# First LayerNorm statistics of two images by identity products on TensorE

**Profiler page.** How to read it: one execution, slowest core, us unless ns; L and a number is a source line. 1 busy time by engine, 2 the same in 40 slices (tenths; PEclk the granted TensorE clock), 3 DMA queues, 4 the chain that set the end, 5 groups by cost and what they waited for, 6 DMA issues and landing times.

```text
span 368.7 us, 6780 instructions
## 1 busy us (share of the span) xinstructions
PE 231.7 (63%) x2452; PEld 194.9 (53%) x2452; DVE 273.5 (74%) x731; ACT 137.3 (37%) x464; POOL 188.2 (51%) x170
## 2 busy tenths in 40 slices
PE   0081889100588875877774564786877998999500
PEld 0071778000577774767664554685875766666200
DVE  0099773799788887974776967776897998988660
ACT  0111222100122322226571634229976665566300
POOL 1005070477777777777777777300008146938700
PEclk9999999755599998799596969699999999999955
DMA  9989993136993333333336363432069830000297
GB/s 134 171 297 160 184 238 84 43 110 155 297 301 106 108 104 100 100 100 103 100 101 153 104 159 101 115 59 60 12 140 229 193 62 0 3 1 2 57 214 184
DMA packets 60416, 45.58 MB, mean 124 GB/s; under 512 B 37920, under 2 KB 54176, under 8 KB 60000
## 3 DMA queue, kind: packets, MB, share of 16 engines
q1 hardware_dynamic: 52064, 25.94, 33.5%
q0 software_dynamic: 6144, 16.79, 15.0%
q10 hardware_dynamic: 2176, 2.43, 3.7%
HBM read 28.49 MB, written 16.65 MB: 122 GB/s over the span
## 4 chain that ended last, share of the span: by engine, by line
DVE 42%; PE 33%; POOL 8%; issue 7%; DMA 5%; ACTq 1%; ACT 1%; DVEq 0%
PE ps_q L882 9%; POOL ring L446 8%; DVE bn L636 5%; PE ps_t L882 5%; DMA bc1c<-in_bc 4%; DVE ring L742 3%; PE ps_t L979 3%; PE ps_t L941 3%; DVE bns L797 3%; DVE vpr L838 2%; DVE xn L742 2%; PE ps_s L1077 2%; DVE xn L777 2%; DVE qt L701 2%; DVE xn L688 2%
## 5 line engine op out<-in xcount | busy, mean ns | idle before, releaser
L446 POOL DMA_INDIRECT ring<-quads,idx x92 | 91.8, 998 | 40.6 <-issue 26.8
L534 ACT COPY xt<-ps_t 128x512 f32<-128x512 f32 (+1 forms) x80 | 40.0, 502 | 89.5 <-PE ps_t L941 83.6
L446 POOL DMA_INDIRECT xn<-quads,idx x36 | 35.9, 998 | 11.0 <-issue 10.7
L941 PE MATMUL ps_t<-kc,xn 128*128 128x128 f32 x100 | 19.1, 292 | 32.1 <-DVE xn L688 20.9
L882 PE MATMUL ps_q<-kvw,xt 128*128 128x128 f32 x256 | 38.6, 301 | 0.0
L882 PE MATMUL ps_q<-comb,xt 128*128 128x228 f32 x128 | 32.7, 382 | 8.1 <-DVE vpr L703 8.0
L882 PEld LDWEIGHTS ps_q<-kvw,xt 128*128 128x128 f32 x256 | 36.1, 218 | 0.1
L742 DVE TENSOR_TENSOR ring<-ring,wt 128x512 f32<-128x512 f32 x46 | 29.6, 685 | 4.0 <-DMA ring<-quads,idx 4.0
L941 PE MATMUL ps_t<-kc,ring 128*128 128x128 f32 x92 | 18.4, 335 | 22.1 <-DVE ring L746 21.9
L941 PEld LDWEIGHTS ps_t<-kc,xn 128*128 128x128 f32 x100 | 13.6, 151 | 34.5 <-DVE xn L688 21.1
L458 POOL TENSOR_TENSOR qt<-xr,st 128x1024 f32<-128x1024 f32 x4 | 9.3, 2362 | 43.4 <-DVE st L658 43.4
(11 more groups left out here) (198 smaller groups left out, 565.0 us busy)
## 6 DMA issues: line engine op xcount, KB each, us to landing
quads<-xn SPq DMA_DIRECT2D x12, 512.0 KB, 8.2
xr<-in_x SPq DMA_DIRECT2D x4, 1024.0 KB, 16.4
x_dram<-xr SPq DMA_DIRECT2D x16, 256.0 KB, 4.4
vpr<-in_rel_bias SPq DMA_DIRECT2D x1, 2048.0 KB, 7.9
vpr<-x_dram SPq DMA_DIRECT2D x8, 256.0 KB, 5.0
vpr<-x_dram SPq DMA_DIRECT2D x2, 1024.0 KB, 10.1
out<-vpr SPq DMA_DIRECT2D x16, 128.0 KB, 2.5
out<-vpr ACTq DMA_DIRECT2D x2, 1024.0 KB, 8.9
```

The costliest lines, as they stand in the source:

```text
L446: nc.gpsimd.indirect_dma_start(to[:, k].rearrange("p q f -> p (q f)"), None, quads[h].rearrange("(t c) f -> t (c f)", c=2), bass.IndirectO ...
L534: nc.scalar.copy(xt[:, n % 2, 0:k].rearrange("p k c -> p (k c)"), ps_t[:, t % 2, 0:k * P]).then_inc(t_free, 1)
L941: ins = nc.tensor.transpose(o[:, P * k:P * k + P], row, ident)
```

**Timings so far.**

| what | value |
|---|---|
| time, median of 3 runs | 369.41 us (369.32 to 370.62) |
| the profiled execution | 370.56 us, span 368.7 us |
| busy: TensorE, VectorE, ScalarE, GpSimd | 231.7, 273.5, 137.3, 188.2 us |
| granted TensorE clock, 0 to 66 us | 1.00 of full |
| first weight transposes on TensorE | 19.70 us |
| first 16 rows normalised by VectorE | 32.39 to 38.37 us (passes of 2.69 and 3.25) |
| GpSimd's passes over its 16 rows | 31.67 to 34.01, 34.08 to 37.28 us |
| the same VectorE pass without GpSimd at work | 1.21 us |
| first transposes of rows | 38.43 us |
| statistics of the second half, VectorE | from 70.58 us, 10.8 us of bn_stats |

**Reference program.**

```python
# x: (4, 64, 64, 64) float32; axes b, a, e, f, the last with stride 1
def _ln_c(v, eps=1e-06):                 # over axis 1 (a)
    m = jnp.mean(v, axis=1, keepdims=True)
    s = jnp.var(v, axis=1, keepdims=True)
    return (v - m) / jnp.sqrt(s + eps)

x = x + conv_attention(_ln_c(x), ...)    # 1x1 products, 5x5 conv -> offsets, bilinear
                                         # samples, scores, softmax, mix, output product
t = tokens(x)
t = t + recurrent_ffn(_ln_t(t), W, V, gamma, beta)
```

**Change tried.** x of the first two images is loaded in four parts of 16 rows. As a part lands, VectorE squares it, and TensorE multiplies x and the squares of it by the identity, 8 rows (512 columns) at a time, accumulating both in two PSUM banks. After the last part VectorE adds the 8 groups of 64 columns of each bank and forms mean and variance. The 32 + 32 bn_stats of the first half are gone. Centring W, its transpose and its copy move behind the positions of the first half. The second half keeps its bn_stats.

```diff
-    steps += [("bn1", 0), ("stats1", 0), ("norm1", 0, 0)]
+    steps += [("stats1", 0), ("norm1", 0, 0)]
...
-    steps += [("conv", 0), ("positions", 0), ("bn1", 1), ("stats1", 1)] + [("norm1", 1, c) for c in range(4)]
+    steps += [("conv", 0), ("positions", 0), ("centre_w",), ("bn1", 1), ("stats1", 1)] + [("norm1", 1, c) for c in range(4)]
...
+        sums = [ps_s[:, 0, :], ps_s[:, 1, :]]
+        squares = [xn[:, 0], qt2[:, TOKENS:].rearrange("p (a f) -> p a f", a=N)]
...
-            for b in range(2):
-                sp.dma_start(xr[N * b:N * b + N, 0], x[b].rearrange("a e f -> e a f")).then_inc(x_in[b], 16)
+            for c in range(4):
+                rows = slice(16 * c, 16 * c + 16)
+                for b in range(2):
+                    sp.dma_start(xr[N * b:N * b + N, 0, rows],
+                                 x[b, rows].rearrange("a e f -> e a f")).then_inc(x_part[c], 16)
...
             act.wait_ge(t_full, 2)
-            nc.scalar.copy(w_bd[:], ps_t[:, 1, 0:P])
             nc.scalar.copy(i50[:, N:QW], ps_t[0:N, 1, P:P + T50]).then_inc(t_free, 1)
...
+            def copy_w():
+                t = t_use["centre_w",]
+                act.wait_ge(t_full, t + 1)
+                nc.scalar.copy(w_bd[:], ps_t[:, t % 2, 0:P]).then_inc(t_free, 1)
...
+            def square(h, rows):
+                nc.vector.tensor_tensor(squares[h][:, rows], xr[:, h, rows], xr[:, h, rows], ALU.mult).then_inc(squared, 1)
+
+            def variance_of_sums(n):
+                m, d, v, q = st[:, n % 2, 0], st[:, n % 2, 1], st[:, n % 2, 2], st[:, n % 2, 3]
+                for k, (total, to) in enumerate(zip(sums, (m, v))):
+                    dve.wait_ge(sums_full, n // 2 * 2 + k + 1)
+                    ins = nc.vector.tensor_reduce(to, total.rearrange("p (a f) -> p f a", f=N), AX.X, ALU.add)
+                    ins.then_inc(sums_read, 1)
+                dve.wait_ge(sums_read, n // 2 * 2 + 2)
+                nc.vector.tensor_scalar(st[:, n % 2, 5], m, 1.0 / N, None, ALU.mult).then_inc(mean_ready, 1)
+                link(nc.vector.scalar_tensor_tensor(d, m, 1.0 / (N * N), m, ALU.mult, ALU.mult))
+                link(nc.vector.scalar_tensor_tensor(q, v, 1.0 / N, d, ALU.mult, ALU.subtract))
+                nc.vector.tensor_scalar(st[:, n % 2, 4], q, 0.0, (LN1_EPS, LN1_EPS, LN2_EPS, LN2_EPS)[n],
+                                        ALU.max, ALU.add).then_inc(var_ready, 1)
...
             def stats1(h):
                 if h == 0:
+                    for c in range(4):
+                        dve.wait_ge(x_part[c], 32)
+                        square(0, slice(16 * c, 16 * c + 16))
                     setup()
-                bn_half(h)
-                variance(h, h)
+                    variance_of_sums(0)
+                else:
+                    bn_half(h)
+                    variance(h, h)
                 inverse(h)
...
+            def add_rows(h, rows, k, first, last):
+                source = (xr[:, h], squares[h])[k]
+                for a in range(rows.start, rows.stop, 8):
+                    ins = nc.tensor.matmul(sums[k], ident, source[:, a:a + 8].rearrange("p a f -> p (a f)"),
+                                           start=(first and a == rows.start), stop=(last and a == rows.stop - 8))
+                if last:
+                    ins.then_inc(sums_full, 1)
+
+            pe.wait_ge(id_in, 16)
+            for c in range(4):
+                rows = slice(16 * c, 16 * c + 16)
+                pe.wait_ge(x_part[c], 32)
+                add_rows(0, rows, 0, c == 0, c == 3)
+                pe.wait_ge(squared, c + 1)
+                add_rows(0, rows, 1, c == 0, c == 3)
             pe.wait_ge(w_in, 16 * N_WEIGHTS)
...
-            pe.wait_ge(setup_dve, 5)
-            nc.tensor.transpose(s1[:, 0:P], w_raw[:], ident).then_inc(t_full, 1)
+            ins.then_inc(t_full, 1)
             s2 = slot(2)
+            pe.wait_ge(setup_dve, 3)
...
+            def turn_w():
+                o = slot(t_use["centre_w",])
+                pe.wait_ge(setup_dve, 5)
+                nc.tensor.transpose(o[:, 0:P], w_raw[:], ident).then_inc(t_full, 1)
```

More of the change, by code:

```diff
@@ L253, in metaformer_kernel @@
         wxf = kvt[:].rearrange("p (h c) -> p h c", h=2)
-        x_in = [sem(f"x_in{b}") for b in range(B)]
+        x_part = [sem(f"x_part{c}") for c in range(4)]
+        x_in = [sem(f"x_in{b}") for b in range(2)]
+        id_in = sem("id_in")
+        squared, sums_full, sums_read = sem("squared"), sem("sums_full"), sem("sums_read")
         w_in = sem("w_in")
@@ L310, in metaformer_kernel @@
         for step in STEPS:
-            if step[0] in ("rows", "conv", "values"):
+            if step[0] in ("rows", "conv", "values", "centre_w"):
                 t_use[step] = n_t
@@ L323, in metaformer_kernel @@
         FC = 8
-        N_WEIGHTS, N_LATE = 11, 7
+        N_WEIGHTS, N_LATE = 10, 7
+        sums = [ps_s[:, 0, :], ps_s[:, 1, :]]
+        squares = [xn[:, 0], qt2[:, TOKENS:].rearrange("p (a f) -> p a f", a=N)]
         def product_done(engine, g):
@@ L351, in _ @@
         def _(sp):
-            for b in range(2):
-                sp.dma_start(xr[N * b:N * b + N, 0], x[b].rearrange("a e f -> e a f")).then_inc(x_in[b], 16)
+            for c in range(4):
[3 more added lines that the diff above has]
+                                 x[b, rows].rearrange("a e f -> e a f")).then_inc(x_part[c], 16)
             sp.dma_start(wc1s, wc1.rearrange("o c y x -> o c (y x)")).then_inc(w_in, 16)
-            for s in range(2):
-                sp.wait_ge(x_in[s], 16)
+            for c in range(4):
+                sp.wait_ge(x_part[c], 32)
             sp.dma_start(kc[:, P:], consts[:, P:]).then_inc(late_in, 16)
@@ L360, in _ @@
             for s in range(2):
-                sp.dma_start(xr[N * s:N * s + N, 1], x[2 + s].rearrange("a e f -> e a f")).then_inc(x_in[2 + s], 16)
+                sp.dma_start(xr[N * s:N * s + N, 1], x[2 + s].rearrange("a e f -> e a f")).then_inc(x_in[s], 16)
             for h in range(2):
@@ L482, in deviation @@
                 nc.scalar.activation(st[:, n % 2, 6], st[:, n % 2, 4], ACT.Sqrt).then_inc(std_ready, 1)
+            act.dma_start(kc[:, 0:P], consts[:, 0:P]).then_inc(id_in, 16)
             loads = [
-                (kc[:, 0:P], consts[:, 0:P]), (wc2t[:], wc2.rearrange("t o -> o t")),
+                (wc2t[:], wc2.rearrange("t o -> o t")),
                 (wq2[:, 0, :], wq), (wq2[:, 1, :], wq),
@@ L580, in copy_probs @@
                                    ps_t[:, t % 2, :]).then_inc(t_free, 1)
-            part = {"rows": copy_rows, "project": copy_product, "conv": offsets, "values": copy_values, "exp0": lambda u: exponentials(u, 0), "exp1": lambda u: exponentials(u, 1),
+            part = {"rows": copy_rows, "centre_w": copy_w, "project": copy_product, "conv": offsets, "values": copy_values, "exp0": lambda u: exponentials(u, 0), "exp1": lambda u: exponentials(u, 1),
                     "turn": copy_probs, "stats1": lambda h: deviation(h) if h else None, "deviation2": lambda h: deviation(2 + h)}
@@ L627, in bn1 @@
                 for s in range(2):
-                    dve.wait_ge(x_in[2 * h + s], 16)
+                    dve.wait_ge(x_in[s], 16)
                 for f in range(N // 2):
@@ L661, in setup @@
             def setup():
+                dve.wait_ge(id_in, 16)
                 dve.wait_ge(w_in, 16 * N_WEIGHTS)
@@ L665, in setup, with centre_w @@
                 nc.vector.tensor_copy(bc1b, bc1c[:].to_broadcast([N, P])).then_inc(setup_dve, 1)
+            def centre_w():
                 dve.wait_ge(raw_in, 16 * 6)
@@ L799, in _ @@
             evacuate = {"a": q_evacuate, "k": kv_evacuate, "n": lambda g: None}
-            part = {"bn1": bn1, "bn2": bn2, "stats1": stats1, "norm1": norm1, "positions": positions, "sample": sample,
+            part = {"centre_w": centre_w, "bn1": bn1, "bn2": bn2, "stats1": stats1, "norm1": norm1, "positions": positions, "sample": sample,
                     "norm2": norm2, "product_stats": product_stats, "project": lambda kind, g: evacuate[kind](g),
@@ L892, in _ @@
             for k in range(TAPS):
-                mm(s1[0:N, P + 2 * k:P + 2 * k + 2], wc1s[:, :, k], wc2t[:])
-            pe.wait_ge(setup_dve, 5)
-            nc.tensor.transpose(s1[:, 0:P], w_raw[:], ident).then_inc(t_full, 1)
+                ins = mm(s1[0:N, P + 2 * k:P + 2 * k + 2], wc1s[:, :, k], wc2t[:])
+            ins.then_inc(t_full, 1)
             s2 = slot(2)
+            pe.wait_ge(setup_dve, 3)
             pe.wait_ge(t_free, 2)
@@ L1034, in mix @@
                 ins.then_inc(y_full, 1)
-            part = {"rows": rows, "project": project, "conv": conv, "values": values, "scores": scores,
+            part = {"centre_w": turn_w, "rows": rows, "project": project, "conv": conv, "values": values, "scores": scores,
                     "turn": turn, "mix": mix}
```

**After the run.** New time over old: 0.9964, so close to no change.

| | before | after |
|---|---|---|
| median (lowest to highest), 20 runs each | 370.23 us (369.28 to 371.82) | 368.79 us (367.47 to 370.58) |
| the profiled execution, its span | 370.56, 368.7 us | 367.65, 365.9 us |
| end of the last bn_stats or sum of the first half | 30.06 us | 22.23 us |
| square root, start | 31.52 us | 31.44 us |
| first transposes of rows | 38.43 us | 36.90 us |

The ratio is 0.9964, with an interval of 0.9949 to 0.9979: about 1.3 us faster, between 0.8 and 1.9.

A forecast was written before the change was run, and what follows sets the result against it. VectorE was taken as the limit in the first 38 us; transposes 1.6 us earlier, less 1.1 for centring W, gave 0.5 us off with some upside: 368.6 us predicted, 8 in 10 between 365.0 and 371.5.

The forecast's parts named there:

- TensorE's sums end near 22.3: First-half statistics: sixteen 512-column products at 0.93 us, 15 us in all, would keep TensorE summing until near 22.3.
- VectorE's gain of 10.9 us of bn_stats is lost to the order on ScalarE: Before the first normalising pass: square root behind ScalarE's weight copies, so at 32.0 instead of 31.52 despite 10.9 us removed.
- The first transposes near 36.8, 1.6 us earlier: First half: GpSimd subtracts early, VectorE's first two passes take about 4.2 instead of 5.98 us, transposes 36.8 instead of 38.4.
- Centring W, moved behind the positions, takes 1.1 us back: Behind the first half's positions: VectorE is again the limit there, so the moved centring costs 1.1 us.
- TensorE at half rate through all sums, the way to the slower side: First-half sums: would take 30 us, delay transposes some 14 us, end at 383 us; slower overall had chance 0.22.
- Faster tap passes as an upside: Fifty tap passes, 6.16 us before: might run faster on a TensorE already at work; some upside, no size given.

**Why the prediction was right in time, and which step failed.**

**The main cause.** The 1.3 us come from one pass of VectorE that no longer waits behind GpSimd. Both subtract the mean from their share of the rows. Before, GpSimd could start at 31.67, as soon as the mean was there, and VectorE, which started after the root at 32.39, needed 2.69 us for a pass that takes 1.22 alone. In the changed kernel the mean is ready at 23.2, GpSimd's subtraction is over by 25.6, and VectorE's pass takes 1.22. Two runs show that this, and not the statistics, is the gain. With the change kept and GpSimd's subtraction started 0.55 us ahead of VectorE's pass again, the ratio to the kernel before was 1.0011 (0.9987 to 1.0036). With none of the change, and that subtraction held back until VectorE could start first, it was 0.9955 (0.9929 to 0.9982), against 0.9964 (0.9949 to 0.9979) for the change, the same within the intervals. With both the change and the subtraction held back like this, it was 0.9951 (0.9926 to 0.9977). Doing the subtraction early also spares VectorE a wait in its second chunk of rows (a pass of 1.21 us instead of 3.36), and the first gather came 0.75 us earlier with it than without; the times do not resolve that. VectorE's second pass, the multiplication, still waits behind one of GpSimd's in every one of these kernels (3.25 us instead of 1.22 alone); no run takes that wait away.

The Trainium skill, SBUF — State Buffer, section "SBUF: two separate sides", has a rule for it: a GpSimd operation that reads SBUF and a VectorE operation with two SBUF inputs hold a shared pair of ports exclusively, and the one that starts first keeps it for its whole instruction. The traces agree: ahead by 0.05 us VectorE took 1.23 us and GpSimd 3.38, behind by 0.55 us VectorE took 2.88 and GpSimd 2.34.

**TensorE's sums end near 22.3: right.** They ended at 22.23 in the profiled execution of the change, and at 23.18 in another one of the same code, where the slow start lasted longer. A product took 0.86 us rather than the forecast 0.93, and the first four passes ran at half rate, as forecast.

**VectorE's gain of 10.9 us of bn_stats is lost to the order on ScalarE: right.** The variance was ready at 25.94 instead of 31.49, and the root started at 31.44 (32.38 in the other execution), where 32.0 was forecast. The weight products start only behind the sums, and the root stands behind their copies. With the root moved ahead of these copies the kernel took 365.63 us (ratio 0.9829, 0.9788 to 0.9869), some 5 us less than the change. So much the statistics on TensorE are worth once the root no longer waits; in the change they gave nothing that the runs show.

**The first transposes near 36.8, 1.6 us earlier: right in time, in part by luck.** They started at 36.90, 1.53 us earlier: VectorE's two passes over its first rows took 4.51 us where 4.2 was forecast and 5.98 stood before. The forecast was added up wrongly: a root 0.48 us later and passes 1.78 us shorter make 1.3 us, and transposes at 37.1. The root then came 0.56 us ahead of its forecast and the passes took 0.31 longer, and the misses nearly cancelled. The reason given, that GpSimd subtracts early, was only half of it: held back until VectorE's pass had started, GpSimd did no harm to VectorE's first pass either (1.23 us).

**Centring W, moved behind the positions, takes 1.1 us back: wrong, and this is the step that failed.** The forecast held VectorE for the limit there. It does start the second half's statistics only 0.72 us earlier, so the 1.1 us are spent as forecast, but not on the path. From 66.45 to 231.83 GpSimd issues 128 gathers back to back, one in 1.30 us, and they follow from the positions, which stand ahead of W. In the profiled executions the first gather came 1.80 us earlier and the last 1.92. With 3.7 us more of VectorE work at that place the ratio was 0.9943 (0.992 to 0.9965), no slower than the change. So the sum of 0.5 us off should have been 1.6 without this term, or 1.3 with the steps to the transposes added up as above; the runs show 1.3, between 0.8 and 1.9. The predicted 368.6 us, 0.8 off with its share of upside, lies so close to the measured 368.79 in part by luck: it counted from 369.41, the median of three runs, and the median of twenty was 370.23.

**TensorE at half rate through all sums, the way to the slower side: did not come.** In the profiled execution only the first four passes took 0.88 us each, the rest 0.43; the granted clock on record is 1.00, the full 2.4 GHz, from 6.5 to 22.3, the slow passes included.

**Faster tap passes as an upside: did not come.** They took 6.16 us as before, behind a TensorE that had worked for 15 us.

**What to carry to other kernels.**

Before an engine is relieved, look for what stands behind it in the program order of the others: here a result that was ready 5.5 us earlier waited for an unrelated queue of copies, and with the new statistics in place, moving one instruction gave some 5 us more. The rows of the kernel before set the bound: its copies ended at 30.11 and its variance was ready at 31.49, so with the order of instructions kept, faster statistics alone could bring the root forward by 1.4 us at most. Where two engines that hinder each other start within a microsecond, decide which one goes first, and let it be the one on the critical path. Before work is moved to a place where an engine looks full, look whether another engine, busy in small steps with only issue between them, sets the pace there.

**What the runs showed of the hardware.**

Two engines that met on SBUF did not share: in each pair the one that started first kept its time (1.22 us for VectorE, 2.34 for GpSimd), and the other's pass grew by 1.0 to 2.2 us, down to a head start of 0.04 us. A small VectorE operation over 64 columns beside GpSimd's subtraction took 2.35 us in the changed kernel, where it took 0.23 with GpSimd idle (the changed kernel with the subtraction held back).

TensorE's granted clock fell from full to 0.50 (1.2 GHz) in the stretch of fifty tap passes of two columns, which kept it busy for 6.16 us, and stayed there until 40.0. The granted clock on record and the durations can part: it says 1.00 over the first four passes of the sums, 3.52 us long where a later four took 1.88, and in the kernel before it still said 1.00 at 39.59, where four 128x228 passes took the same 1.89 us, against 0.94 for four of them a few us later. So a granted clock is read beside the durations.
